# A vision tower on one core: engines walk two half-batches in orders of their own, no identity products, expert tiles in pairs

## What was changed

Four strings take the place of the one, so that each engine walks the phases in its own order. PSUM banks still go by TensorE's order, and each signal counts its events in the order of the engine that sends it. All identity products go; the places for them stay, with a count of zero. Expert tiles are handled in pairs: both tiles are turned, then both get their fc1, then the previous pair gets its fc2, and VectorE and ScalarE follow in the same grouping; the buffers of the weighted second bias grow from two to four.

```diff
-IDLE_T = {("B", 1): 11, ("D", 1): 8, ("F", 1): 25, ("G", 1): 9, ("H", 0): 10, ("H", 1): 12}
-IDLE_R = 19
-IDLE_O = {("B", 0): 12, ("C", 0): 12, ("C", 1): 15, ("G", 1): 14}
-IDLE_CUM, IDLE_SLOT, IDLE_ROWS = 9, 6, 24
+IDLE = {}
...
-ORDER = ("0100001010110110101011001000010101010101001010011011011100101001101101010101100100101010011011011010100101010110010111")
+ORDER_PE = ("0100010101011001000100101001101101110001001111110001110000110101001101010011101001001010011010110101001101011011000111")
+ORDER_DVE = ("0100010101011000100101001001101011101001011011010110110001001100110100110101101001001100011011010101010101011010010111")
+ORDER_ACT = ("1000101010001100101000011010001111110001100110101101101010010100110101100110011010011100011000110101100100110100011111")
+ORDER_POOL = ("0100101000110010110011101000110011010110001010001100111100100010101110101010110001001001111011011010101011000001111011")
...
+PE_STEPS, DVE_STEPS, ACT_STEPS, POOL_STEPS = map(schedule, (ORDER_PE, ORDER_DVE, ORDER_ACT, ORDER_POOL))
...
-            for n, ph, q in SCHEDULE:
+            for n, ph, q in POOL_STEPS:
...
-            for n, ph, q in SCHEDULE:
+            for n, ph, q in ACT_STEPS:
...
+            for now in tiles:
+                for j in now:
+                    weigh_b2(j)
+                for j in now:
+                    bias = prm("b1")[:, MT * j:MT * j + MT] if j < NE else b1cur[:, j % BBUFS]
+                    if j >= NE:
+                        act.wait_ge(b1_ready, j - NE + 1)
+                    act.wait_ge(fc1_done, MT * (j + 1))
+                    for m in range(MT):
+                        sc.activation(hT[j % HTS][:, m], PS[2 * (j % 2) + m % 2][:, TILE * (m // 2):TILE * (m // 2) + TILE], ACT.Gelu,
+                                      bias=bias[:, m:m + 1]).then_inc(gelu_done, 1)
...
-            for n, ph, q in SCHEDULE:
+            seen = set()
+            for n, ph, q in DVE_STEPS:
+                first = (n, ph) not in seen
...
-            def keep_busy(j, n):
-
-                b, k = where[j]
-                if k:
+            def keep_busy(key, j):
+
+                n, (b, k) = IDLE.get(key, 0), where[j]
+                if n and k:
                     pe.wait_ge(bank_read[b], k)
                 for _ in range(n):
                     mm(PS[b][:, 0:128], ident, ident, start=True, stop=True)
...
-            for n, ph, q in SCHEDULE:
+            seen = set()
+            for n, ph, q in PE_STEPS:
...
-            for _ in range(IDLE_ROWS):
+            for _ in range(IDLE.get(("rows",), 0)):
                 mm(PS[6][:, 0:128], ident, ident, start=True, stop=True)
-            tiles = [range(j, j + 1) for j in range(TILES)]
...
+        tiles = [range(j, min(j + 2, TILES)) for j in range(0, TILES, 2)]
```

More of the change, by code:

```diff
@@ L95 @@
 COLS = NE * DEEP + 1
-XBUFS, XTS, YBUFS, HTS = 8, 4, 4, 4
+XBUFS, XTS, YBUFS, HTS, BBUFS = 8, 4, 4, 4, 4
 AHEAD = 3
@@ L117, with schedule @@
           + [("H", p) for p in ("T", "G", "C")])
-ORDER = ("0100001010110110101011001000010101010101001010011011011100101001101101010101100100101010011011011010100101010110010111")
[L122 to L127, removed]
+ORDER_PE = ("0100010101011001000100101001101101110001001111110001110000110101001101010011101001001010011010110101001101011011000111")
+ORDER_DVE = ("0100010101011000100101001001101011101001011011010110110001001100110100110101101001001100011011010101010101011010010111")
+ORDER_ACT = ("1000101010001100101000011010001111110001100110101101101010010100110101100110011010011100011000110101100100110100011111")
+ORDER_POOL = ("0100101000110010110011101000110011010110001010001100111100100010101110101010110001001001111011011010101011000001111011")
+def schedule(order):
+    steps, at = [], [0, 0]
+    for q in map(int, order):
+        steps.append(PHASES[at[q]] + (q,))
+        at[q] += 1
+    assert at == [len(PHASES)] * 2
+    assert [q for n, p, q in steps if (n, p) == ("H", "C")] == [0, 1]
+    return steps
+PE_STEPS, DVE_STEPS, ACT_STEPS, POOL_STEPS = map(schedule, (ORDER_PE, ORDER_DVE, ORDER_ACT, ORDER_POOL))
 NEXT_LN = {("tok", "P"): "A", ("A", "P"): "B", ("B", "P"): "C", ("C", "P"): "D", ("D", "P"): "D2", ("D2", "P"): "E",
@@ L187, in job_order @@
 def job_order():
-    jobs = [j for step in SCHEDULE for j in phase_jobs(*step)]
+    jobs = [j for step in PE_STEPS for j in phase_jobs(*step)]
     return jobs + [("count",)]
@@ L290, in build_tower @@
         nq = sb("n_quant", [96, 2, B, GAP], FB16)
-        b1cur = sb("expert_b1", [128, 2, MT])
+        b1cur = sb("expert_b1", [128, BBUFS, MT])
         I32 = mybir.dt.int32
@@ L315, in build_tower @@
         entry = vflat[:, 0:PAIRS * TOPK * 3 * COLS].rearrange("p (x w c) -> p x w c", w=3, c=COLS)
-        b2g = vflat[:, PAIRS * TOPK * 3 * COLS:PAIRS * TOPK * 3 * COLS + 2 * D].rearrange("p (b d) -> p b d", d=D)
+        b2g = vflat[:, PAIRS * TOPK * 3 * COLS:PAIRS * TOPK * 3 * COLS + BBUFS * D].rearrange("p (b d) -> p b d", d=D)
         b2w = oT_raw
@@ L409, in build_tower @@
         load_all = {n: 64 * len(segs) for n, segs in LOADS}
[L411 to L417, removed]
@@ L418, in build_tower, with steps, norms_by @@
-        var_ready = Signal(sem("var_ready"), lns)
-        rstd_ready = Signal(sem("rstd_ready"), lns)
+        def steps(order, *which):
+            return [(n, q) for n, ph, q in order if (n, ph) in which]
+        def norms_by(order):
+            return [e for n, ph, q in order for e in ([(NEXT_LN[n, ph], q)] if (n, ph) in NEXT_LN else [("Cqk", q)] if ph == "K" else [])]
+        norms = [(n, q) for n, ph, q in ACT_STEPS if ph == "T" or n == "G2"]
+        g_done = Signal(sem("g_done"), [c for _, q in steps(DVE_STEPS, ("G2", "P")) for c in (2 * q, 2 * q + 1)])
@@ L420, in build_tower @@
+        var_ready = Signal(sem("var_ready"), norms_by(DVE_STEPS))
+        rstd_ready = Signal(sem("rstd_ready"), norms_by(POOL_STEPS))
         xn_ready = Signal(sem("xn_ready"), norms)
-        h_plus = Signal(sem("h_plus"), steps(*[(n, "T") for n in "ABCDEFG"]))
-        h_plus_d = Signal(sem("h_plus_d"), [q for _, q in steps(("D", "P"))])
-        smax = [(n, q, x) for n, q in steps(*[(n, "S") for n in "BDG"]) for x in range(SB)]
+        h_plus = Signal(sem("h_plus"), steps(POOL_STEPS, *[(n, "T") for n in "ABCDEFG"]))
@@ L424, in build_tower, with column @@
+        h_plus_d = Signal(sem("h_plus_d"), [q for _, q in steps(POOL_STEPS, ("D", "P"))])
+        smax = [(n, q, x) for n, q in steps(ACT_STEPS, *[(n, "S") for n in "BDG"]) for x in range(SB)]
         exp_ready = Signal(sem("exp_ready"), smax)
[L425 to L428, removed]
+        def column(order, ph):
+            return [p for _, q in steps(order, ("C", ph)) for p in range(P8 * q, P8 * q + P8)]
@@ L429, in build_tower @@
+        col_exp = Signal(sem("col_exp"), column(ACT_STEPS, "X"))
+        et_ready = Signal(sem("et_ready"), column(DVE_STEPS, "N"))
+        elu_exp = Signal(sem("elu_exp"), [e for _, q in steps(ACT_STEPS, ("A", "F")) for e in [("q", q, f) for f in range(2)]
                                           + [("k", p) for p in range(P8 * q, P8 * q + P8)]])
-        kqn_ready = Signal(sem("kqn_ready"), [q for _, q in steps(("C", "R"))])
+        kqn_ready = Signal(sem("kqn_ready"), [q for _, q in steps(DVE_STEPS, ("C", "R"))])
@@ L436, in build_tower @@
         hid_mixed = sem("hid_mixed")
[L438 to L441, removed]
+        gates = (("B", "G"), ("H", "G"))
+        gate_sub = Signal(sem("gate_sub"), steps(DVE_STEPS, *gates))
+        gate_exp = Signal(sem("gate_exp"), steps(ACT_STEPS, *gates))
+        disp_ready = Signal(sem("disp_ready"), steps(DVE_STEPS, *gates))
+        picked_ready = Signal(sem("picked_ready"), [q for _, q in steps(DVE_STEPS, ("H", "G"))])
         wconv = sem("w8_converted")
-        nq_ready = Signal(sem("nq_ready"), [(q, s) for _, q in steps(("F", "T")) for s in range(2)])
+        nq_ready = Signal(sem("nq_ready"), [(q, s) for _, q in steps(DVE_STEPS, ("F", "T")) for s in range(2)])
         dve_chain = sem("dve_chain")
@@ L446, in build_tower @@
         pool_chain = sem("pool_chain")
-        octs = [q for _, q in steps(("H", "C"))]
-        picked_ready = Signal(sem("picked_ready"), octs)
+        octs = range(2)
         spots_ready = Signal(sem("spots_ready"), octs)
@@ L950, in _, with weigh_b2 @@
             act.wait_ge(*evacuated(("table",)))
-            for j in range(TILES):
-                b = j % 2
+            def weigh_b2(j):
+                if j >= BBUFS:
+                    act.wait_ge(y_ready, j - BBUFS + 1)
                 if j < NE:
-                    bias, second, gate = prm("b1")[:, MT * j:MT * j + MT], b2w[:, D * j:D * j + D], slot_gate[:, DEEP * j:DEEP * j + 1]
+                    second, gate = b2w[:, D * j:D * j + D], slot_gate[:, DEEP * j:DEEP * j + 1]
                 else:
@@ L959, in _ @@
                     e = act.value_load(tile_of[0:1, 0, j - NE:j - NE + 1], min_val=0, max_val=NE - 1)
```

(42 more changed lines are left out.)

## What the kernel has to compute

```python
h = tok(x)                        # 36 patches of 768 values plus a class token
h = h + linear_attention(ln(h))   # A: 12 heads of 16
h = h + softmax_attention(ln(h))  # B: qkv with a top-2-of-8 LoRA
h = h + column_attention(ln(h))   # C: q and k normalised, softmax over queries
h = h + two_branch_block(ln(h))   # D, D2: images 0-7 full width, 8-15 a mix of three widths
h = h + poly_attention(ln(h))     # E: relu(1 + s + s*s/2), normalised
h = h + int8_linear(ln(h))        # F
h = h + ln(a + softmax_attention(a)) , a = ln(h)    # G
xf = ln(h)                                          # H: 592 rows
top_g, top_i = top_k(softmax(xf @ Wr + br), 2)      # 8 experts, 192 -> 768 -> 192
out = h + sum_e w_e * (gelu(xf @ W1[e] + b1[e]) @ W2[e] + b2[e])
```

## Where the time went without the edit

| | before |
|---|---|
| median of 3 runs | 560.98 us (552.79 to 561.58) |
| profiled execution | 559.4 us, its span 557.3 us |
| mean granted TensorE clock | 0.872 |
| busy PE / PEld / DVE / ACT / POOL | 448.4 / 391.7 / 281.7 / 174.0 / 122.3 us |

### Profiler output for the unedited kernel

One profiled execution on the slowest core, in us unless ns is written; L12 is line 12 of the kernel. 1 busy time (PEld: TensorE's weight loads), 2 busy tenths in 40 slices (PEclk: granted clock), 3 DMA queues, 4 the chain that ended last, 5 costly groups with the idle time before them and its releaser, 6 DMA issues.

```text
span 557.3 us, 11274 instructions
## 1 busy us (share of the span) xinstructions
PE 448.4 (80%) x4406; PEld 391.7 (70%) x4406; DVE 281.7 (51%) x862; ACT 174.0 (31%) x460; POOL 122.3 (22%) x169
## 2 busy tenths in 40 slices
PE   5879586966987868769798978687879689999990
PEld 4836474855875857658687767676679578999990
DVE  2455654564347656372814473756895763222211
ACT  0222121231143134142443742123541203444440
POOL 7111620000213121030203120222001217642221
PEclk9978787897797797687978998887996889999996
DMA  8546000000006000000000053010039123898003
GB/s 320 118 127 170 0 2 2 2 1 1 1 1 192 1 1 0 2 1 3 1 1 0 2 150 107 2 58 1 2 99 277 36 63 99 281 303 269 22 21 112
DMA packets 26318, 39.73 MB, mean 71 GB/s; under 512 B 5612, under 2 KB 17916, under 8 KB 26268
## 3 DMA queue, kind: packets, MB, share of 16 engines
q1 hardware_dynamic: 24348, 34.99, 21.0%
q0 software_dynamic: 1632, 3.34, 2.0%
q10 hardware_dynamic: 288, 0.70, 0.4%
HBM read 35.43 MB, written 3.59 MB: 70 GB/s over the span
## 4 chain that ended last, share of the span: by engine, by line
PE 56%; DVE 27%; ACT 7%; issue 5%; POOL 3%; DMA 2%; POOLq 0%; SPq 0%; DVEq 0%; ACTq 0%
PE bank L1647 7%; PE bank L1670 7%; PE bank L1600 5%; PE bank L1892 5%; PE bank L1683 3%; PE bank L1562 3%; DVE stats L1000 3%; ACT xn L797 3%; PE bank L1904 3%; DVE scores L1076 3%; PE bank L1553 3%; DVE score_max L1075 2%; PE bank L1875 2%; PE bank L1605 2%; PE bank L1618 2%
## 5 line engine op out<-in xcount | busy, mean ns | idle before, releaser
L658 POOL TENSOR_TENSOR rstd<-rstd_tmp,minus_half 101x4 f32<-101x4 f32 x20 | 20.3, 1016 | 264.5 <-DVE rstd_tmp L1010 264.4
L1553 PE MATMUL bank<-constants 128*128 128x128 f32 x380 | 51.4, 297 | 0.5 <-DVE scores L1076 0.5
L1553 PEld LDWEIGHTS bank<-constants 128*128 128x128 f32 x380 | 48.5, 210 | 2.6 <-issue 1.6
L1892 PE MATMUL bank<-vblk,et 101*64 101x34 f32 (+1 forms) x960 | 37.3, 237 | 13.4 <-ACT et L925 7.5
L797 ACT ACTIVATE xn<-h,minus_mean_rstd,rstd 101x192 f32<-101x192 f32 x64 | 29.9, 552 | 55.8 <-POOL minus_mean_rstd L665 55.8
L1892 PEld LDWEIGHTS bank<-vblk,et 101*64 101x64 f32 (+1 forms) x960 | 36.1, 145 | 15.6 <-issue 12.3
L1875 PE MATMUL bank<-packing,scores 101*101 101x101 f32 x240 | 31.4, 301 | 1.5 <-DVE vblk L1064 1.5
L1875 PEld LDWEIGHTS bank<-packing,scores 101*101 101x101 f32 x240 | 30.0, 216 | 3.0 <-issue 3.0
L1600 PE MATMUL bank<-weights,nT 128*101 128x192 f32 (+2 forms) x128 | 30.6, 382 | 0.0
L1562 PE MATMUL bank<-constants,x_y 101*128 101x101 f32 x72 | 12.5, 313 | 21.5 <-ACT x_y L803 11.4
L1600 PEld LDWEIGHTS bank<-weights,nT 128*101 128x101 f32 x128 | 20.3, 182 | 8.2 <-issue 8.1
(11 more groups left out here) (343 smaller groups left out, 985.9 us busy)
## 6 DMA issues: line engine op xcount, KB each, us to landing
weights<-in_w SPq DMA_DIRECT2D x7, 576.0 KB, 5.0
weights<-in_w SPq DMA_DIRECT2D x7, 384.0 KB, 4.1
scores<-in_patches SPq DMA_DIRECT2D x4, 606.0 KB, 7.1
scores<-in_w SPq DMA_DIRECT2D x4, 576.0 KB, 5.9
weights<-in_wpack SPq DMA_DIRECT2D x12, 144.0 KB, 3.1
scores<-in_w SPq DMA_DIRECT2D x4, 384.0 KB, 5.0
weights<-in_w SPq DMA_DIRECT2D x14, 96.0 KB, 4.3
weights<-in_wpack SPq DMA_DIRECT2D x6, 216.0 KB, 3.1
```

The lines of the kernel that those rows point to most:

```text
L658: link(g.tensor_tensor(rstd[0:ROWS, a], rtmp[0:ROWS, a], mhalf[0:ROWS, a], ALU.pow))
L1553: mm(PS[b][:, 0:128], ident, ident, start=True, stop=True)
L1892: last = mm(ps[GAP * pr:GAP * pr + m, VW * i + gw * g:VW * i + gw * (g + 1)], et[0:ROWS, q, g, at:at + m], vblk[0:ROWS, im, g], start=True ...
```

## Expected

TensorE was taken to bound most stretches (56% of the chain, VectorE 27%). 561 us - 8 (identity products) + 15 (clock) - 15 (separate orders) + 0 (expert tiles) gave about 553 us, range 533 to 578.

## Measured

The kernel now needs 5.8% less time.

The kernel after takes 526.17 us (median of 10 runs, 520.85 to 527.32) against 559.77 us for the kernel before in as many runs (552.79 to 564.41): a ratio of 0.9417 with a 95% interval of 0.9371 to 0.9463, 33.6 us or 5.8% faster. The forecast was 553 us with a range from 533 to 578.

What follows compares the result with a forecast made beforehand.

Steps and rivals of the forecast that it cites:

- Where the time was: Expert tiles: TensorE busy all the time at full clock, so pairing them counts as nothing, or 1 us lost.
- The separate orders: Phases: engines no longer stand at one half's wait; a tenth of VectorE's 150 us of chain, 15 us saved.
- The identity products: Phases and ahead of the tiles: 51.4 us of TensorE time goes; beyond the waits they cover, 8 us saved.
- the 561 us that the sum started from: Whole kernel: the starting time of the sum, 561 us, before the terms were taken off or added.
- The clock: Of 16 filled gaps some eight end in one more low-clock stretch, six on the path: 15 us lost.

## Looking back

### Why the prediction was wrong

**The main cause.** The kernel is 33.6 us faster because ScalarE and VectorE no longer walk the phases in TensorE's order. With the kernel after put on one order for all engines, no identity products and paired tiles kept, it took 583.95 us, 25 us more than before the change; with VectorE alone on an order of its own 564.13 us; with all four 526.17 us. ScalarE's string, given the other three, is worth 39.6 us; GpSimd's brought nothing where ScalarE walked in TensorE's order. The old common order without identity products took 568.18 us, so it was better than the new one of TensorE for all; whether another common order would come nearer to 526.17 us is not shown.

In the traces most of ScalarE's 39.6 us is one kind of wait: TensorE waited 40.1 us for ScalarE's normalised rows with ScalarE on TensorE's order and 11.3 us with ScalarE on its own. ScalarE took half 0's score exponentials first, whose inputs VectorE had still to write. The Trainium skill, "PSUM — Partial Sum Buffer", section "Engine vs sequencer instructions", says that the queues of ScalarE, VectorE and GpSimd are strictly first in, first out. The trace with ScalarE on TensorE's order agrees: rows ready at 85.7 us were normalised at 99.23 us, behind four exponentials that waited for VectorE, and TensorE stood idle for 6.54 us.

**Where the time was: right.** The forecast put nothing on the expert tiles and everything on the phases. The part behind the phases took 97.95 us before and 98.4 us after, and with single tiles put back the kernel took 527.84 us. The reason given for it, that TensorE is saturated there, was only half of it: pairs run 4.375 us a tile against 4.57, which is some 3 us over 17 tiles, and lose it again at the start, where the first fc1 begins at 436.62 us and not at 433.81.

**The separate orders: the right mechanism, priced on the wrong engine and too low.** This is the main step that failed. The forecast said that an engine no longer stands at one half's wait while the other half's operands are ready, and took a tenth of VectorE's 150 us on the chain, 15 us; ScalarE it put at nothing. Measured, the new orders bring 27.5 us with the same products in both kernels (531.65 against 559.1 us) and about 40 us without any (527.84 against 568.18 us, tiles one at a time in both), and the larger part hung on ScalarE's string. The tenth rested on no row. What the trace of the kernel before offered was the list of waits (engine and line, what it waited for, us in total, times, longest), not the shares of the chain:

```profile
ACT scores L903 <- DVE scores L1076: 33.5, 24, 9.4
...
PE bank L1562 <- ACT xn L797: 17.4, 7, 4.2
...
PE bank L1562 <- ACT x_y L803: 11.4, 2, 6.0
```

TensorE stood 28.8 us for ScalarE's normalised rows, and ScalarE 33.5 us for VectorE's scores; in the kernel after the second is 8.0 us in 11 waits. Behind such a pair one has to ask whether the rows were ready and queued behind the scores. In the kernel before ScalarE is busy for 31% of the span and held 7% of the chain, so it looked harmless; an engine that is mostly idle can hold the others up by the order in which it takes its work.

With the identity products left out under both orders, the first of TensorE's waits reads 23.6 us under the old common order, against 11.3 us in the kernel after:

```profile
PE bank L1562 <- ACT xn L797: 23.6, 9, 6.0
```

**The identity products: the net near for the old orders, wrong in sign for the new.** This step failed too. The forecast took 8 us saved and 15 us lost to the clock, so that leaving them out would cost 7 us net. Under the old common order leaving them out cost 9 us (568.18 against 559.1 us), but that the forecast comes near is luck, since both its terms were too small: in the phases 16.8 us were saved and 25.6 us lost to the clock. (The chain of the phases held 14.2 us of products, of which the forecast listed 10.5.) Under the new orders 25.6 us were saved and 19.8 us lost, and leaving them out gains 5.5 us (526.17 against 531.65 us; two series not timed side by side, whose runs don't overlap while the intervals of their ratios do). The terms were added to the one for the orders as if they did not touch it. They do: a product that fills a wait is nearly free, and there were fewer waits to fill. Before, 51.4 us of products filled 34.6 us of waits; put back under the new orders, 53.1 us of them filled 27.5 us. Of the 27 us between the sum of the forecast, 553 us, and the 526.17 us measured, 12.5 us are the orders and 12.5 us the products when the orders are changed first; when the products go first, 25 us are the orders. The rest is nearly all in the 561 us that the sum started from.

**The clock: fell as forecast; its price was set too low.** In the phases the granted clock went from 0.86 to 0.81. As it has two levels, 1.2 and 2.4 GHz, that is about 129 us at the lower before (0.28 of 459.35) and 163 us after (0.38 of 427.92). The forecast counted eight stretches of 5 us more at the low clock, of 2.5 us each. The stretch that it was read from held 3.53 us of TensorE work, of which half speed can account for at most 1.8 us. But leaving out the products under the old order added some 96 us at the low clock and 25.6 us to TensorE's useful work, and under the new orders some 50 us and 19.8 us. The Trainium skill, "TensorE: Matmul & The Clock Gate", section "HAM oscillation — how this bites in real kernels", counts half of the throttled time as extra time. By that estimate these are 48 and 25 us; the traces, with 25.6 and 19.8 us, stay below it both times, far below it under the old order. TensorE is without work for part of the time at the low clock, as the stretch of the kernel after from 400 to 415 us shows (length, busy us by engine, clock, DMA share, GB/s):

```profile
400.00:415.00 15.00, 5.48 (x34) 4.91 (x34) 11.56 (x41) 2.51 (x6) 3.42 (x5) 0.50 0.27 61
```

TensorE has 5.48 us of work in 15 at half speed, VectorE 11.56.

**The range.** The range went from 533 to 578 us; the low end allowed 20 us more than the sum for a change of 118-step orders on four engines. The uncertain terms were bounded by no row: in 146.0 us of the phases TensorE did no useful work before, and in 102.2 us after. A range on a schedule change should take its low end from those waits.

### What to carry to other kernels

When several in-order engines share two independent streams of work, give each engine its own interleaving of them: an engine that feeds the bottleneck should take the work that the bottleneck needs next as soon as its inputs are there, in front of work that it would only wait for. Look for it in the trace where the bottleneck waits for an engine that was itself waiting, while the awaited operands were ready. Work that only keeps the clock up is fitted to the waits that it fills: when the order changes, time the kernel again with it and without it.

### What the runs showed of the hardware that was not expected

With the identity products left out the granted clock in the phases fell from 0.86 to 0.76 under the old order and from 0.87 to 0.81 under the new one, and TensorE's useful work grew by 25.6 and 19.8 us; the kernel's time moved by +9 and -5.5 us. So a higher granted clock did not go with a shorter kernel under the new orders. In the kernel after the clock stayed at 0.50 from 385 to 436.6 us, through a stretch in which TensorE was busy 11.16 of 12.92 us, and came up during the first pair of tiles (start and end, length, busy us by engine, clock, DMA share, GB/s):

```profile
415.00:427.92 12.92, 11.16 (x66) 10.45 (x66) 5.71 (x18) 0.00 (x0) 2.21 (x3) 0.50 0.13 36
...
436.62:445.00 8.38, 7.77 (x61) 7.29 (x61) 2.30 (x9) 2.73 (x11) 6.36 (x23) 0.77 0.30 83
445.00:450.00 5.00, 5.00 (x50) 4.63 (x50) 0.00 (x0) 3.02 (x12) 2.31 (x3) 1.00 0.44 125
```
